# Centring W2 at an earlier place in VectorE's order

**Profiler page.** How to read it: one execution, slowest core, us unless ns; L and a number is a source line. 1 busy time by engine, 2 the same in 40 slices (tenths; PEclk the granted TensorE clock), 3 DMA queues, 4 the chain that set the end, 5 groups by cost and what they waited for, 6 DMA issues and landing times.

```text
span 174.5 us, 4429 instructions
## 1 busy us (share of the span) xinstructions
PE 152.5 (87%) x1667; PEld 134.9 (77%) x1667; DVE 125.8 (72%) x402; ACT 96.3 (55%) x232; POOL 69.3 (40%) x120
## 2 busy tenths in 40 slices
PE   0579999978799989999999993979899999999990
PEld 0556899967367658989898992969899979899890
DVE  6045656767466997698989889999999657666641
ACT  0227695565686076979797938475730513655030
POOL 2003346675200044446464655252776235223511
PEclk9999999999999999999999999699999999999999
DMA  5999990012000000000000000000000000010101
GB/s 202 297 341 330 402 316 11 4 2 4 0 0 4 0 0 6 2 4 0 4 0 4 2 2 4 0 0 0 4 0 0 15 11 24 7 41 9 40 3 45
DMA packets 6904, 9.32 MB, mean 53 GB/s; under 512 B 3267, under 2 KB 4579, under 8 KB 6884
## 3 DMA queue, kind: packets, MB, share of 16 engines
q1 hardware_dynamic: 6146, 7.22, 13.7%
q10 hardware_dynamic: 738, 1.84, 3.2%
HBM read 8.25 MB, written 0.80 MB: 52 GB/s over the span
## 4 chain that ended last, share of the span: by engine, by line
PE 49%; issue 15%; DVE 14%; POOL 9%; ACT 5%; DMA 5%; ACTq 1%; POOLq 0%; DVEq 0%
PE ps_w L503 9%; PE ps_o L551 9%; PE ps_b L536 5%; DMA flat<-in_w_t 5%; PE ps_c L440 3%; PE ps_l L474 2%; PE ps_l L521 2%; POOL h L1095 2%; PE ps_w L635 2%; PE ps_o L458 2%; ACT signs L799 2%; PE ps_b L474 2%; DVE wide L1399 2%; DVE wide L1224 2%; PE ps_o L474 2%
## 5 line engine op out<-in xcount | busy, mean ns | idle before, releaser
L503 PE MATMUL ps_w<-hT_all,wqkv_sb 96*128 96x128 f32 (+1 forms) x192 | 27.3, 285 | 0.0
L503 PEld LDWEIGHTS ps_w<-hT_all,wqkv_sb 96*128 96x128 f32 x192 | 23.6, 191 | 0.8
L551 PE MATMUL ps_o<-wout_sb,oT 128*128 128x192 f32 x96 | 19.7, 341 | 0.0
L799 ACT ACTIVATE signs<-lo,cand 128x896 bf16<-128x896 uint16 x16 | 16.6, 1039 | 2.3 <-DVE cand L1206 2.3
L799 ACT ACTIVATE signs<-hi,cand 128x896 bf16<-128x896 uint16 x15 | 15.6, 1040 | 3.3 <-DVE cand L1206 3.1
L1037 POOL TENSOR_TENSOR wwp<-w_s,wp 128x780 f32<-128x780 f32 x5 | 9.2, 1839 | 20.2 <-DVE cmask L1198 20.2
L440 PEld LDWEIGHTS ps_c<-twos_bf,cmask 128*128 128x128 bf16 x359 | 13.2, 96 | 5.0 <-DVE cmask L1198 3.9
L551 PEld LDWEIGHTS ps_o<-wout_sb,oT 128*128 128x128 f32 x96 | 15.8, 196 | 0.0
L536 PE MATMUL ps_b<-pi,ri_sb 128*128 128x132 f32 x96 | 15.6, 301 | 0.0
L1047 POOL TENSOR_TENSOR oT<-wp,att 128x768 f32<-128x768 f32 x8 | 13.3, 1667 | 5.1 <-DVE att L1352 5.1
L1206 DVE SCALAR_TENSOR_TENSOR cand<-ps_c,qs,base 128x1 f32<-128x1 f32 x31 | 6.8, 218 | 11.1 <-PE ps_c L450 10.6
(11 more groups left out here) (215 smaller groups left out, 423.7 us busy)
## 6 DMA issues: line engine op xcount, KB each, us to landing
x_sb<-in_x_t SPq DMA_DIRECT2D x8, 384.0 KB, 11.6
out<-fin SPq DMA_DIRECT2D x16, 48.0 KB, 1.9
flat<-in_w_flat SPq DMA_DIRECT2D x2, 288.0 KB, 7.0
tokw_sb<-in_tok_w ACTq DMA_DIRECT2D x1, 576.0 KB, 5.1
flat<-in_w_t ACTq DMA_DIRECT2D x2, 288.0 KB, 7.5
wqkv_sb<-in_w_qkv SPq DMA_DIRECT2D x2, 288.0 KB, 11.6
wout_sb<-in_w_out SPq DMA_DIRECT2D x1, 576.0 KB, 16.1
w1t_sb<-in_w_t SPq DMA_DIRECT2D x2, 288.0 KB, 15.2
```

What stands on the lines that cost most here:

```text
L503: last = nc.tensor.matmul(ps_w[:, c // 3, (c % 3) * n:(c % 3 + 1) * n], wqkv_sb[:, k, c * P:(c + 1) * P], hT_all[:, k, at:at + n], start=( ...
L551: last = nc.tensor.matmul(ps_o[:, 0:D], oT[:, t % 2, c, :], wout_sb[:, c, :], start=(c == 0), stop=(c == C - 1))
L799: nc.scalar.activation(signs[:], keys[:, ONES_COLS:], ACT.Sign, bias=cand[:], scale=-key_scale(r), accum_out=part[:, 2:3])
```

**Starting point.**

| what | value |
|---|---|
| median of three runs (lowest to highest) | 177.66 us (177.41 to 179.33) |
| the profiled execution's own time | 176.25 us |
| its span in the trace | 174.5 us |
| TensorE (PE) busy | 152.5 us, 87% |
| VectorE (DVE) busy | 125.8 us, 72% |
| ScalarE (ACT) busy | 96.3 us, 55% |
| GpSimd (POOL) busy | 69.3 us, 40% |
| TensorE busy from 124 to 138 us | all 14.00 us |
| TensorE busy from 138 to 174.5 us | 31.52 of 36.50 us |
| VectorE busy from 124 to 132 us | 3.79 + 3.90 of 8.00 us |
| granted TensorE clock, mean | 0.99 |

**Computes.**

```python
def _sparse_ternary_linear(x, W, b, sparsity):
    absW = jnp.abs(W)
    scale = jnp.mean(absW)
    thresh = jnp.quantile(absW, sparsity)
    q = jnp.sign(W) * (absW > thresh).astype(W.dtype)
    return jnp.einsum('bnd,hd->bnh', x, q * scale) + b
h = _layernorm(x, ln1_g, ln1_b)
h = _sparse_ternary_linear(h, W1, b1, sparsity)
h = jax.nn.gelu(h)
h = _layernorm(h, ln2_g, ln2_b)
h = _sparse_ternary_linear(h, W2, b2, sparsity)
```

**Modification.** The call of `centre_w2` on VectorE moves up by eight calls, ahead of `weigh(s + 1)` with s = 6. No operation is added, removed or resized, and the programs of the other engines stay as they are.

```diff
             take_out(s - 1)
+            centre_w2()
             weigh(s + 1)
             sum_dots(s + 1)
             stats_mid(s - 1)
@@
             invert_att(s + 1)
             stats_mid(s)
             aggr_mid(s)
-            centre_w2()
             sum_squares(0)
             split_y(2)
             common_row()
```

**Forecast.** TensorE was taken to set the pace, with VectorE only just ahead. Sum of squares 1.0 us later, plus 0.3 for GpSimd's product, less 0.18 slack, gave about 1.1 us: 178.8 us, range 177.7 to 179.8.

**Outcome.** The edit cost 1.4% of the run time.

The changed kernel took 179.99 us (179.22 to 182.22) beside 177.53 us before (four runs of each): ratio 1.0143, with a 95% interval of 1.0098 to 1.0187. It is slower by some 2.5 us. The profiled execution was a disturbed one (182.22 us): its first loads landed later (the weight load that the chain of work ending last hangs on was done at 14.26 us instead of 10.42), and the column sums start 127.24 - 123.14 = 4.10 us later than in the trace before, though the change touches nothing ahead of them.

The account below looks back on a forecast made before the run.

Parts of the forecast that it names:

- a slowdown of over 1%: Whole kernel: ending slower than before by over 1%, given a chance of 0.18; within 1% had 0.79, faster by over 1% 0.03.
- VectorE stand some 1.6 us: VectorE, at the moved centring: it reaches the wait for the column sums early and stands some 1.6 us.
- the centring shrink: VectorE, centring in its new place: about 2.3 us instead of 2.94, away from GpSimd's product of tile 7.
- the weighing and what follows: VectorE, between the moved centring and the sum of squares: 4.49 us as before, taken as 4.5.
- the sum of squares was to start 1.0 us later: VectorE, first sum of squares: starts near 132.2 us instead of 131.17, about 1.0 later.
- TensorE would gain nothing: TensorE, use of the centred weights: they weren't late before, so having them early gains nothing.
- the delay would not be won back: TensorE behind hidden tile 2: busy for 31.52 of the last 36.50 us, so little of the delay can be won back.
- the other outcome it named: Not slower: split delayed 0.5 us, no new contention, taken up by TensorE's later idle time; kernel ends at 177.6 us.
- The slack: TensorE before hidden tile 2: the split ends 0.18 us before its first products, taken off the delay.
- The step that failed: VectorE, sum of squares beside GpSimd's product: estimated 0.3 us more, from half of the 0.6 us lost by a centring step.

**Why the prediction fell short.**

The prediction was 178.8 us, 1.1 us slower, within 177.7 to 179.8. The kernel came out at 179.99 us, slower by 1.43%, some 2.5 us. The direction was right, the size too small; a slowdown of over 1% had been given a chance of 0.18.

**The main cause.** On TensorE, the first products of the hidden layer's tile 2 start 1.86 us later, measured from the start of the column sums (12.06 us instead of 10.20; the three traces of the changed kernel had 12.06, 12.07 and 12.06), and 1.80 us of it are still there at the end of the span. This delay comes from VectorE and has two parts. The first is a wait: VectorE works in order, and the moved centring makes it stand for the column sums (1.57 us) with the weighing of tile 7 behind it. The second is a hold: the wait pushes GpSimd's product of tile 7 on to the sum of squares, which then takes 1.58 us instead of 0.55.

Two other orders tell the parts apart. With the centring put two calls later than in the changed kernel, behind tile 7's sum of dots, VectorE no longer stood and the hold stayed: tile 2 started 10.39 us behind the column sums, and the kernel took 178.06 us beside 177.63. With the release of GpSimd's product put behind the split of tile 2, the wait stayed and the sum of squares was no longer held: 11.02 us, and 177.78 us beside 177.63. So, against the 12.06 us of the changed kernel, leaving out the hold gives 1.04 us back and leaving out the wait 1.67. Alone, over the 10.20 us of before, the hold costs 0.19 us and the wait 0.82, together less than 1.86. That is because each alone is set off against the same gain: VectorE saves some 0.7 us in either order, most of it because the centring no longer meets the product, and only one such gain, with the one small slack of TensorE, stands against both delays.

**What was right.** The prediction had VectorE stand some 1.6 us: 1.57 in the trace. It had the centring shrink from 2.94 to about 2.3 us, because it would no longer meet GpSimd's product: 131.87 - 129.49 = 2.38. It had the weighing and what follows at 4.5 us: 136.19 - 131.87 = 4.32. So the sum of squares was to start 1.0 us later, and it started 0.92 later. It also held that TensorE would gain nothing from having the centred weights early, and that the delay would not be won back: 1.86 us at tile 2, 1.80 at the end. With that, the other outcome it named fell, a delay of 0.5 us at the split that TensorE's later idle time takes up: the last step of the split started 1.94 us later. The slack was mis-sized a little: the 1.94 us on VectorE became 1.86 on TensorE, so 0.08 us were taken up and not 0.18.

**The step that failed.** The prediction saw that GpSimd's product would now fall beside the sum of squares, and put this at 0.3 us, half of the 0.6 us that one step of the centring had lost beside the product before. The first step of the sum of squares took 1.58 us instead of 0.55: 1.03 us more, not 0.3. Half of another operation's loss was no measure. What counts is how much of the product is left when VectorE's operation starts, and the trace of before had it. The product started at 127.92 and took 1.47 us, and the column means, in whose place the sum of squares now stands, started at 128.23, 0.31 us into it. So 1.16 us of the product were left, and an operation that is held loses a little less than what is left. The step of the centring that the estimate was drawn from shows the same: it was the first of the six, which started at 128.59 us (last line of the next timeline) with 0.80 us of the product left, and lost 1.015 - 0.406 = 0.61 us. In the changed kernel the product starts 0.31 us ahead of the sum of squares again and ends 135.88 + 1.47 = 137.35; the sum of squares ends at 137.77, 0.42 us later, which is most of its own 0.55. With this term at 1.03 the sum would have been about 177.66 + 1.0 + 1.03 - 0.18 = 179.5 us; the rest of the measured time stays open (below).

The Trainium skill, on its page "SBUF — State Buffer" in the sections "Who interferes with whom" and "Summary: rules for kernel authors", says that a VectorE instruction with two inputs in SBUF contends with a GpSimd instruction that reads SBUF, and that the one that issues second is fully blocked. The traces agree: the sum of squares has two such inputs and lasts 1.58 us beside the product, 0.53 us with the product moved away. A case of the other order fits, though no run took it apart: tile 6's product starts with 121.79 + 1.29 - 121.96 = 1.12 us of VectorE's ternary step left and lasts 2.45 us, where tile 7's lasts 1.47, in the timeline of the kernel before:

```profile
121.79 1.29 DVE L1456 SCALAR_TENSOR_TENSOR w_work<-cmask 128x1152 f32<-128x1152 bf16 x1
121.96 2.45 POOL L1047 TENSOR_TENSOR oT<-wp,att 128x768 f32<-128x768 f32 x1 [0.35 <-DVE att L1352]
...
128.59 2.66 DVE L1472 SCALAR_TENSOR_TENSOR w2g<-w_work,gb_s,col_mean 128x192 f32<-128x192 f32 x6
```

**What stays open.** The two delays are 1.8 us, a ratio of 1.010. The timed ratios of the changed kernel were 1.0143, 1.0161 and 1.0123; the interval of the second (from 1.0119) doesn't reach down to 1.010. The kernel before, timed against itself, gave 1.0010 (0.9968 to 1.0052). In one of the three traces TensorE's granted clock fell to its lower level (0.50) behind the new stalls, and that execution lost 1.6 us more; if this happens in part of the executions, it could make up the rest. But with TensorE kept busy through the stalls by products whose result nobody reads, the ratio was 1.0135 (1.0090 to 1.0180), which neither bears this out nor rules it out. A later start isn't ruled out either: the first total of the bisection, which lies ahead of everything that was changed, came at 18.0, 15.4 and 15.8 us in the traces of the changed kernel, at 14.2 and 15.3 in the two of the kernel before, and these are too few to tell it from chance. So about 0.7 us of the loss is not explained by what was shown.

**What to carry to other kernels.**

Moving work to where its input is just becoming ready puts a wait at the head of an in-order engine, and everything behind it pays; ask first whether its consumer was ever waiting. When a reordering slides two engines' work over each other, look for pairs of VectorE and GpSimd operations that hold each other up, and price the collision by what is left of the earlier operation when the later one starts (here 1.16 us left, 1.03 us lost), not by a share of what another operation lost. With the same centring placed two calls later, where VectorE had other work until the sums were there, nearly all of the loss was gone (1.0038, where the changed kernel beside it had 1.0161).

**What was not expected of the hardware.**

- An operation with a single tensor input was held as well: with GpSimd's product moved on to it, VectorE's subtract-and-scale of a 128x192 float32 tile in SBUF (`yn`) took 1.56 us, where it took 0.37 us in the kernel before. The column means, the same kind of operation but reading PSUM, took 0.33 us in the middle of that product. The Trainium skill, on its page "SBUF — State Buffer" in the section "Who interferes with whom", says that tensor_scalar can, on conditions on its operands, enter a mode that uses both ports and then can contend with GpSimd; the 1.56 us agree. The line of the kernel before:

```profile
133.35 0.37 DVE L1485 TENSOR_SCALAR yn<-h,mv,rs 128x192 f32<-128x192 f32 x1
```

- TensorE's clock fell to 1.2 GHz behind stalls of 1.01 and 0.45 us in one of three traces of the changed kernel, with the same instructions; behind the same stalls it stayed at 2.4 GHz in the two others.
- The time of the first total of the bisection, ahead of everything that was changed, lay between 14.2 and 18.0 us from run to run, while the 30 rounds behind it took 83.8 or 83.9 us in every trace looked at.
